# Second mixture: gelu in place in PSUM, a third PSUM bank for the up products, GpSimd tied to ACT's w2 pieces, more unread products

**Profile.** One profiled execution on the slowest core, in us unless ns is written; L12 is line 12 of the kernel. 1 busy time (PEld: TensorE's weight loads), 2 busy tenths in 40 slices (PEclk: granted clock), 3 DMA queues, 4 the chain that ended last, 5 costly groups with the idle time before them and its releaser, 6 DMA issues. The chain is left out here.

```text
span 674.3 us, 12699 instructions
## 1 busy us (share of the span) xinstructions
PE 581.6 (86%) x4689; PEld 398.2 (59%) x4689; DVE 516.3 (77%) x1029; ACT 359.5 (53%) x700; POOL 183.7 (27%) x296
## 2 busy tenths in 40 slices
PE   3989999998389999984989999999999956998894
PEld 2745555555357888873864444444444443888893
DVE  5797888885647766676759899999998468899726
ACT  3226677774245444442221788888888726155542
POOL 4334545554012222231320001111111001246620
PEclk9959999999769999995985899999999987698997
DMA  4534564542231111001260243534432134314431
GB/s 167 69 89 69 78 90 82 85 85 49 55 117 48 47 47 47 24 1 50 32 76 1 33 58 56 69 48 65 61 54 53 40 133 129 121 47 159 125 79 62
DMA packets 27542, 47.16 MB, mean 70 GB/s; under 512 B 13232, under 2 KB 18464, under 8 KB 26208
## 3 DMA queue, kind: packets, MB, share of 16 engines
q1 hardware_dynamic: 22112, 39.11, 28.3%
q0 software_dynamic: 4288, 7.20, 3.9%
q10 hardware_dynamic: 1088, 0.13, 0.1%
HBM read 25.22 MB, written 7.83 MB: 49 GB/s over the span
## 5 line engine op out<-in xcount | busy, mean ns | idle before, releaser
L467 ACT ACTIVATE probs<-ps 128x512 f32<-128x512 f32 x448 | 213.3, 562 | 79.8 <-PE ps L384 79.3
L360 PE MATMUL ps<-k_stack,q_stack 62*128 62x512 f32 x448 | 175.1, 468 | 7.4 <-DVE row_max L560 3.3
L384 PE MATMUL ps<-q_stack,k_stack 64*128 64x512 f32 x448 | 160.5, 436 | 10.2 <-ACT probs L467 6.4
L563 DVE TENSOR_REDUCE row_max<-ps 128x1 f32<-128x1024 f32 x128 | 149.9, 1215 | 16.8 <-PE ps L360 16.8
L384 PEld LDWEIGHTS ps<-q_stack,k_stack 64*128 64x128 f32 x448 | 76.2, 190 | 82.1 <-ACT probs L467 65.9
L399 PE MATMUL ps<-probs,v_ones 128*32 128x256 f32 (+7 forms) x2048 | 116.1, 343 | 2.6 <-ACT probs L467 1.4
L360 PEld LDWEIGHTS ps<-k_stack,q_stack 62*128 62x128 f32 x448 | 80.4, 200 | 37.8 <-DVE row_max L563 16.9
L560 DVE CUSTOM_DVE_ANT_0 y_sums<-ps,wide_mask 128x1024 f32<-128x1024 f32 (+7 forms) x128 | 91.4, 755 | 13.5 <-PE ps L360 12.3
L399 PEld LDWEIGHTS ps<-probs,v_ones 128*32 128x32 f32 x2048 | 51.4, 110 | 45.5 <-ACT probs L467 15.0
L899 POOL TENSOR_TENSOR w_chunk_l_m<-y_sums,w_chunk_h_m 128x512 fp32r<-128x512 f32 (+1 forms) x24 | 24.2, 1032 | 102.6 <-ACT w_chunk_h_m L957 95.3
L518 POOL TENSOR_SCALAR_AFFINE_SELECT probs<-probs 128x128 f32<-128x128 f32 x128 | 39.1, 313 | 45.7 <-ACT probs L467 44.4
(11 more groups left out here) (209 smaller groups left out, 1121.5 us busy)
## 6 DMA issues: line engine op xcount, KB each, us to landing
y_sums<-in_w_experts SPq DMA_DIRECT2D x8, 1024.0 KB, 4.7
y_sums<-in_w_chunks SPq DMA_DIRECT2D x12, 384.0 KB, 3.1
q_stack<-part_rows SPq DMA_DIRECT2D x32, 128.0 KB, 3.4
k_stack<-part_rows SPq DMA_DIRECT2D x32, 128.0 KB, 3.9
head_sums<-sums POOLq DMA_DIRECT2D x28, 128.0 KB, 2.0
q_stack<-part_rows SPq DMA_DIRECT2D x32, 64.0 KB, 4.0
k_stack<-part_rows SPq DMA_DIRECT2D x32, 64.0 KB, 4.0
q_stack<-max_rows SPq DMA_DIRECT2D x128, 2.0 KB
```

Of the source, the lines that this page charges most:

```text
L360: mm = pe.matmul(scores_bank(s, a, b), stack("q_stack", h, slice(0, TOP))[:, qt * P:(qt + 1) * P], stack("k_stack", h, slice(0, TOP))[:, a ...
L384: pe.matmul(bank(at % 3, 0, b - a), stack("k_stack", h, slice(0, SIDE))[:, kt * P:(kt + 1) * P], stack("q_stack", h, slice(0, SIDE))[:, a: ...
L467: act.activation(probs[:, t % 4, a:b], bank(at % 3, 0, b - a), ACT.Exp).then_inc(exp_done, 1)
L563: dve.tensor_reduce(row_max[:, h % 2, qt:qt + 1], scores_bank(s, 0, end), AX.X, ALU.max).then_inc(scores_free, 1)
```

**Old kernel.**

| | us |
|---|---|
| median of 3 runs | 675.67 |
| lowest, highest | 674.67, 679.52 |
| the profiled execution | 676.05 |
| its span on the profile | 674.3 |

**Reference program.**

```python
logits = flat_x @ Wg + bg                     # 1024 tokens, 4 experts
top_vals, top_idx = jax.lax.top_k(logits, 2)
probs = softmax of the two chosen logits, 0 elsewhere
for i in range(4):
    score = jnp.where(assigned to i, probs[:, i], -inf)
    sel_p, sel_idx = jax.lax.top_k(score, 256)    # capacity 256
    tok = flat_x[sel_idx]
    h = gelu(tok @ W1[i])                     # 256 x 1024
    y = h @ W2[i] * p
    out = out.at[sel_idx].add(y)
```

**Change tried.**

- ACT writes the gelu over the up product in PSUM and copies g_h from there; VectorE subtracts g_h from PSUM. The buffers `gelu` in SBUF go.
- In the first three experts the up groups go round three banks, 6, 7 and 0 (HOT); the last keeps two. A group waits for the g_l of the last group in its bank, and ACT's gelu waits only for its product.
- GpSimd's w2 pieces wait for ACT's pieces alone; the first of an expert also for that expert's eight one-hots.
- Unread products: 12 instead of 7 ahead of the transposes, 2 more ahead of the row, 4 instead of 3 behind it, and 4, 3, 3, 2, 2, 1, 0, 0 among the ranks.

```diff
@@ -1087,7 +1087,6 @@
         slot_token = sb("slot_token", [P, E1, ST], U32)
         x_slots = sb("x_slots", [P, ST, D])
         xg_h, xg_l = sb("xg_h", [P, KD, CAP], F32R), sb("xg_l", [P, KD, CAP], F32R)
-        gelu = borrowed(mem, 2 * KD * H1 + KD * E1, 4 * CAP).rearrange("p (b c) -> p b c", b=2)
         g_h, g_l = sb("g_h", [P, MT1 * CAP], F32R), sb("g_l", [P, MT1 * CAP], F32R)
         p_slot = sb("p_slot", [P, 2, ST])
         scaled = sb("scaled", [P, E1, ST, D])
@@ -1122,6 +1121,15 @@
         NQ = MT1 // 2
         W_AT = lambda e, n: 2 * n + e % 2
 
+        def up_bank(n):
+
+            e, q = n // NQ, n % NQ
+            return (UP, UP + 1, HOT)[n % 3] if e < LAST else UP + q % 2
+
+        def up_before(n):
+
+            return max((m for m in range(n) if up_bank(m) == up_bank(n)), default=None)
+
         def before(a):
 
             at = a * NT - a * (a - 1) // 2
@@ -1166,8 +1174,8 @@
                 pool.wait_ge(w_high[1], NQ * e + q + 1)
                 if e == 0:
                     pool.wait_ge(row_ready, 1)
-                else:
-                    pool.wait_ge(gl_ready, NQ * (e - 1) + q + 1)
+                elif q == 0:
+                    pool.wait_ge(hot_ready, NT * (e + 1))
                 pool.tensor_tensor(w_l[:, W_AT(e, 1), cols], raw[:, 1, cols], w_h[:, W_AT(e, 1), cols].bitcast(F32), ALU.subtract
                                    ).then_inc(w_low[1], 1)
 
@@ -1239,13 +1247,11 @@
                 for q in range(NQ):
                     n = NQ * e + q
                     act.wait_ge(up_ready, n + 1)
-                    if n >= 2:
-                        act.wait_ge(gl_ready, n - 1)
-                    act.activation(gelu[:, q % 2, :], bank(UP + q % 2), ACT.Gelu).then_inc(gelu_ready, 1)
+                    act.activation(bank(up_bank(n)), bank(up_bank(n)), ACT.Gelu).then_inc(gelu_ready, 1)
                     act.wait_ge(gelu_ready, n + 1)
                     if e:
                         act.wait_ge(down_ready, e)
-                    act.activation(g_h[:, q * HALF:(q + 1) * HALF], gelu[:, q % 2, :], ACT.Copy).then_inc(gh_ready, 1)
+                    act.activation(g_h[:, q * HALF:(q + 1) * HALF], bank(up_bank(n)), ACT.Copy).then_inc(gh_ready, 1)
                     if e < LAST:
                         split_piece(e + 1, q)
                     if e == LAST:
@@ -1296,7 +1302,7 @@
                         mm = pe.matmul(bank(SMALL, t, 1), before(a)[:, (t - a) * P:(t - a + 1) * P], ones[:, 0:1],
                                        start=(a == 0 and t == 0), stop=a == t, skip_group_check=True)
                     if e == 0:
-                        keep_warm((2, 2, 1, 1, 1, 0, 0, 0)[a])
+                        keep_warm((4, 3, 3, 2, 2, 1, 0, 0)[a])
                     if a == NT - 1:
                         mm.then_inc(rank_ready, 1)
                 if e + 1 < E1:
@@ -1342,15 +1348,16 @@
                         mm = pe.transpose(bank(XG, k * CAP + s * P, P), x_slots[:, s, k * P:(k + 1) * P], consts[:, C_ID:C_ID + P])
                 mm.then_inc(gathered, 1)
 
-            keep_warm(7)
+            keep_warm(12)
             pe.wait_ge(parts_ready, 2)
             pe.wait_ge(preset, 4)
             for n in range(2):
                 for t in range(4 * n, 4 * n + 4):
                     mm = pe.matmul(bank(XG + n, t % 4 * P, P)[0:2 * E1, :], slot_cols[:, t, 0:2, :].rearrange("p l e -> p (l e)"), ident[:, :], start=True, stop=True)
                 mm.then_inc(turned_ready, 1)
+            keep_warm(2)
             row(0)
-            keep_warm(3)
+            keep_warm(4)
             ranks(0)
             gather_first()
             slots(0)
@@ -1359,12 +1366,12 @@
                 pe.wait_ge(w_low[0], e + 1)
                 for q in range(NQ):
                     n = NQ * e + q
-                    if n >= 2:
-                        pe.wait_ge(gelu_ready, n - 1)
+                    if up_before(n) is not None:
+                        pe.wait_ge(gl_ready, up_before(n) + 1)
                     for half in range(2):
                         for k in range(KD):
                             w = slice(k * H1 + (2 * q + half) * P, k * H1 + (2 * q + half + 1) * P)
-                            mm = product(pe, bank(UP + q % 2, half * CAP, CAP), (w_h[:, W_AT(e, 0), w], w_l[:, W_AT(e, 0), w]),
+                            mm = product(pe, bank(up_bank(n), half * CAP, CAP), (w_h[:, W_AT(e, 0), w], w_l[:, W_AT(e, 0), w]),
                                          (xg_h[:, k, :], xg_l[:, k, :]), k == 0, k == KD - 1)
                     mm.then_inc(up_ready, 1)
                     if e == LAST:
@@ -1498,7 +1505,7 @@
                     n = NQ * e + q
                     dve.wait_ge(gh_ready, n + 1)
                     cols = slice(q * HALF, (q + 1) * HALF)
-                    dve.tensor_tensor(g_l[:, cols], gelu[:, q % 2, :], g_h[:, cols].bitcast(F32), ALU.subtract
+                    dve.tensor_tensor(g_l[:, cols], bank(up_bank(n)), g_h[:, cols].bitcast(F32), ALU.subtract
                                       ).then_inc(gl_ready, 1)
                     if e + 2 < E1:
                         compare(e + 2, q, q + 1 if q < NQ - 1 else NT)
```

**Outcome.** Run time went down by 0.81%.

The median fell from 675.8 us (12 runs beside these) to 672.09 (12 runs, 669.38 to 673.62); the ratio on record is 0.9919 with a 95% interval of 0.9892 to 0.9946 (it isn't the quotient of the two medians, which is 0.9945). The forecast was 668.9, by the profiled execution's 676.05 a ratio of 0.9894. So the sign was right, and the gain fell short: 3.7 us between the medians where 7.1 was forecast, 0.81% by the ratio where 1.06% was. A second measurement beside other runs of before gave 670.69 against 678.18, ratio 0.9901 (0.9864 to 0.9938). The profiled execution took 673.42 us.

A forecast was written before the change was run, and what follows sets the result against it. TensorE, busy 86%, was held up by VectorE's g_l standing still beside GpSimd, with clock falls behind. Gains 1.7 − 1.0 + 0.4 + 3.0 + 3.0 = 7.1 us took 676.05 to 668.9; range 664.5 to 674.

The forecast's parts named there:

- ranks and gather (R): Ahead of the experts: with more unread products the clock stays up, and the first up product comes 1.7 us earlier.
- first expert: First up group at half clock, 1.0 us lost on the path; take_slots and the fetch behind it 0.4 earlier.
- second expert: Fourth g_l no longer stands still beside GpSimd; with 0.15 for the second g_l, 3.0 us gained.
- third expert: g_l no longer loses 0.95, slots, fetch and pieces come earlier, last expert starts at 641.2 instead of 644.19: 3.0 gained.
- last expert: No GpSimd pieces run in it, so 0.
- G_l from PSUM: VectorE's subtraction reading PSUM should take 0.69 us beside GpSimd; the gain is the end of its standing still.
- Third bank: Up groups wait for the g_l three groups back: taken as 0, or 0.7 us if a g_l is late.
- Rival 5: GpSimd's longer block gives the gain back through weights_low, 1.25 us in each of three experts: 672.7 us; chance 0.06.
- Unread products and the clock: Added products ahead of and among the ranks keep the clock up, gaining 1.7 us; its later fall costs 1.0.
- rival 1: The clock stays up behind the gather, 1.0 us more gained: 667.9 us; chance 0.18.
- stick out by 0.3: Five added products ahead of the transposes hide in TensorE's 1.84 us wait for slot_cols; at half clock 0.3 us would not.

The follow-up runs named there:

- after again: The changed kernel, unaltered, measured a second time beside other runs of before: 670.69 against 678.18 us, ratio 0.9901.
- the binding alone: Against before, only GpSimd's wait changed: pieces wait for ACT's pieces and the eight one-hots, no longer for g_l; 681.14 against 677.69 us, ratio 1.0067.
- take_slots first: Against after, VectorE's take_slots moved ahead of the compare beside it in the first and second experts; 669.25 us against before's 676.66, ratio 0.9885.
- seven first products: Against after, 7 instead of 12 unread products ahead of the transposes; 672.37 us against before's 676.66, ratio 0.9931.

**Why the prediction was right or wrong.**

| step | forecast | after | after again |
|---|---|---|---|
| ranks and gather (R) | -1.7 | -0.42 | -1.45 |
| first expert | +1.0 - 0.4 | +0.84 | -0.45 |
| second expert | -3.0 | -3.28 | -3.26 |
| third expert | -3.0 | -3.58 | -3.59 |
| last expert | 0 | 0 | 0 |
| sum | -7.1 | -6.4 | -8.8 |

Differences in us against before's profiled execution. That the sum of after lies only 0.7 from the forecast is in part luck: R gave 1.3 less than forecast, and the second and third experts 0.9 more.

*G_l from PSUM: right in mechanism, place and size.* It carries the whole gain: with everything else taken back the gain stays, and without it the binding costs 2.3 us in the same two experts. Costing the ACT forms at 0.6 us was right (16 gelus of 585 ns, 16 copies of 599), and g_l at 0.69 was. The third expert gave 0.6 more than forecast: I had GpSimd's block begin 8.4 us into the expert (634.45 less 626.05) and weights_low at its end, 12.15 in; the block began 7.96 in, and weights_low 11.52 in, when ACT's copy of w1 was there and the block all but over.

The Trainium skill ("VectorE: DVE Perf Modes", section "The TRN2 errata — SBUF-src ops pay a fixed extra latency per instruction") gives VectorE 120 fixed cycles from PSUM against 58 from SBUF, by my estimate 65 ns more for a subtraction from PSUM. The sixteen of 682 to 692 ns don't show it: a g_l from SBUF takes 0.69 us too where GpSimd makes no w_l piece, as the four of the last expert do in the run with the binding alone. The Trainium skill also says ("SBUF — State Buffer", section "Who interferes with whom") that a VectorE instruction with two SBUF inputs contends with a GpSimd instruction that reads SBUF. The traces agree: the g_l of 4.26 us with two, those of 0.69 with one.

A rival is that g_l stood still because it read y_sums, the memory that GpSimd's pieces read too, and not because it took no operand from PSUM. No run tests it by itself, but before's trace speaks against it. In the first layer GpSimd adds bias_o to x, and two small VectorE instructions that share no memory with it stand still beside it:

```profile
41.54 5.52 POOL L511 TENSOR_TENSOR x<-x,bias_o 128x256 f32<-128x256 f32 x8 [13.51 <-DMA x<-in_x_tok]
...
45.03 0.69 DVE L569 TENSOR_SCALAR max_parts<-row_max 128x8 fp32r<-128x8 f32 x1
45.75 0.65 DVE L571 SCALAR_TENSOR_TENSOR max_parts<-row_max,max_parts 128x8 fp32r<-128x8 f32 x1
```

The median of either line's 32 instructions is 0.17 us. The first of the two has a single input tensor in SBUF, so an instruction with two isn't the only one that can be held up.

*Third bank: right at 0.* Rival 5, the longer block that gives the gain back through weights_low, cost 0.4 us in the second expert (2.65 against 2.28) and 1.7 in the first; the first was in my sum as 2.2.

*Unread products and the clock: the step that failed.* I took from one course the gain (1.7, the clock stays up from 565 on) and from the other the loss (1.0, it falls in the hole). The runs show two courses. In the four executions with all the new products and the clock up at 565 or 566, it stayed up to the end of the first expert: R 25.10 to 25.24 against 26.55, first expert 18.35 to 19.20. That is rival 1, with 1.45 in R where I had 1.7. In the three with an open hole where it came up at 573 or 574, the twelve products at half clock held up the first row by 1.0 to 1.2 us, and the clock fell behind the hole: R 26.13 to 26.28 against 25.78 to 25.90 with the old products, first expert 20.0 against 18.7 (after, and after with the old products), together some 1.6 us lost. In the runs of the new products alone they are worth nothing (0.9996). My "stick out by 0.3" at half clock was too small: I took half the rate for the five added products only, but the seven ahead of them, 1.90 us in before, slowed down with them, and the twelve took 4.81.

*The base: one execution.* The sum was made against a profiled execution whose router began at 561.26. In thirteen profiles of these kernels, which share all code up to there, it begins between 560.94 and 565.28, 562.5 in the mean. In after's profile it is 565.28, 4.0 us later than in before's. Most of that delay is there early in the span, in the first layer (VectorE's L612, in before, then in after):

```profile
150.01 1.29 DVE L612 TENSOR_TENSOR y_sums<-y_sums 128x1024 f32<-128x1024 f32 x1 [1.26 <-DMA y_sums<-sum_rows]
```

```profile
153.54 1.31 DVE L612 TENSOR_TENSOR y_sums<-y_sums 128x1024 f32<-128x1024 f32 x1 [0.57 <-DMA y_sums<-sum_rows]
```

Its cause wasn't looked for; the change doesn't touch that code. It is why the two spans differ by 2.7 us only, though the stages differ by 6.4. And the 1.4 us that the clock cost behind before's third-expert stall isn't lost in each execution, as the run with the new products alone showed; that can be one reason why the median gains less than the two profiles say.

How often each course occurs is known only roughly. Of the thirteen profiles six have the early rise. A run without a profile has a mean granted clock on record, which doesn't say where the clock was up, but time goes with it: of after with two banks, four runs at 0.912 to 0.914 took 671.72 to 673.96 us, and four at 0.920 to 0.924 took 667.05 to 670.96. Of after's own runs one in twelve had 0.918 or more in the first measurement and four in seven in the second. So the two measurements may hold the courses in different shares.

**What to carry to other kernels.**

Where a VectorE instruction with two SBUF operands stands still beside GpSimd, try to move one operand to PSUM, where an ACT stage can leave its result in place: here that took g_l from 2.96 to 0.69 us. Look for what else on that engine still reads SBUF twice (here weights_low), and see whether GpSimd's block can be over sooner (3.99 to 3.07 us with take_slots first). Price a stall by its own length, and put what the clock adds behind it into the range, not into the sum. Before adding up gains and losses that hang on the clock, write down which course each belongs to, and never take the best of one and the worst of the other.

**What the runs showed that was not expected.**

- The clock's later course went with when it first rose: at 565 or 566 (six profiles), or at 571 to 574 (seven). From the router's first product that is 3.5 to 3.7 us or 8.8 to 9.3 us, and nothing between. Both occurred with the same code, and the same hole of 3 us (1.84 of slot products, 1.21 of waiting) went ahead of a fall in after and not in after again. What decides between the two wasn't found.
- With seven first products a wait of 1.85 us for slot_cols went ahead of a fall at 572, and with twelve a wait of 0.7 didn't: there the five products are worth 2.3 us of R (27.39 against 25.10, one execution each).
- It can also be GpSimd that stands still. In before's third expert weights_low began 0.22 us ahead of a w_l piece and took its usual 2.28 us; the piece took 3.19 instead of some 1.3:

```profile
638.39 2.28 DVE L1410 TENSOR_TENSOR w_l_m<-y_sums,w_h_m 128x2048 fp32r<-128x2048 f32 x1
...
638.61 3.19 POOL L1171 TENSOR_TENSOR w_l_m<-y_sums,w_h_m 128x512 fp32r<-128x512 f32 x1 [0.70 <-DVE g_l_m L1501]
```

- ACT from PSUM to PSUM is no slower than from PSUM to SBUF: 585 ns against 592.
